# Squares kept in the decays, blocks aged and turned one step sooner, fewer zero products in a delta-rule decoder

**Profiler page.** How to read it: one execution, slowest core, us unless ns; L and a number is a source line. 1 busy time by engine, 2 the same in 40 slices (tenths; PEclk the granted TensorE clock), 3 DMA queues, 4 the chain that set the end, 5 groups by cost and what they waited for, 6 DMA issues and landing times. The chain is left out here.

```text
span 759.8 us, 11121 instructions; the slowest of 8 cores (746.7 to 759.8 us)
## 1 busy us (share of the span) xinstructions
PE 622.3 (82%) x3720; PEld 445.1 (59%) x3720; DVE 404.4 (53%) x1272; ACT 275.6 (36%) x790; POOL 213.0 (28%) x343
## 2 busy tenths in 40 slices
PE   3999997757887887887585898699789798099997
PEld 2777775434656555855373465488555554077775
DVE  3766674764797797288513475411264665232222
ACT  1666665305424415233303565421052373021110
POOL 0243337743586676081101290000100100000000
PEclk9999998586689577559695597889776899589999
DMA  4343421654221221021207910194000000000000
GB/s 115 126 146 126 146 91 66 131 88 111 85 78 61 83 80 60 29 82 44 97 0 122 201 43 2 49 334 200 0 1 1 1 1 1 26 1 0 1 2 14
DMA packets 29075, 54.08 MB, mean 71 GB/s; under 512 B 17973, under 2 KB 19895, under 8 KB 27960
## 3 DMA queue, kind: packets, MB, share of 16 engines
q1 hardware_dynamic: 29018, 53.37, 24.7%
HBM read 50.47 MB, written 1.44 MB: 68 GB/s over the span
## 5 line engine op out<-in xcount | busy, mean ns | idle before, releaser
L552 DVE SCALAR_TENSOR_TENSOR a_acc<-bank,a_scalars,a_acc 128x254 f32<-128x254 f32 (+2 forms) x144 | 59.2, 472 | 30.3 <-ACT a_acc L973 30.0
L1135 PE MATMUL bank<-a_xnT,a_wbuf 128*128 128x256 f32 x320 | 73.5, 385 | 0.0
L1135 PEld LDWEIGHTS bank<-a_xnT,a_wbuf 128*128 128x128 f32 x320 | 61.2, 193 | 9.5 <-issue 1.5
L1171 PEld LDWEIGHTS bank<-a_head,a_beta 128*128 128x128 f32 x256 | 46.3, 261 | 5.6 <-DVE a_head L724 3.7
L1171 PE MATMUL bank<-a_head,a_beta 128*128 128x128 f32 (+3 forms) x256 | 44.4, 334 | 1.5 <-DVE a_head L724 1.5
L2141 DVE TENSOR_TENSOR e_hidden<-e_gated,bank 128x256 f32<-128x256 f32 x28 | 11.8, 421 | 62.7 <-PE bank L2202 62.7
L2157 ACT ACTIVATE e_gated<-bank 128x256 f32<-128x256 f32 x28 | 10.8, 384 | 73.2 <-PE bank L2194 71.0
L787 POOL TENSOR_TENSOR a_head<-a_head,a_beta 128x256 f32<-128x256 f32 x16 | 13.0, 810 | 77.0 <-ACT a_head L991 77.0
L1210 PE MATMUL bank<-a_spread_near,a_xn 64*128 64x128 f32 (+1 forms) x128 | 25.7, 487 | 8.2 <-ACT a_xn L1032 7.3
L2208 PE MATMUL bank<-g_moe_down,e_hidden 128*128 128x256 f32 x112 | 31.4, 404 | 0.5 <-DVE e_hidden L2141 0.5
L2194 PE MATMUL bank<-e_xnT,w_moe_gate 128*128 128x256 f32 x112 | 30.2, 394 | 0.0
(11 more groups left out here) (319 smaller groups left out, 1504.2 us busy)
## 6 DMA issues: line engine op xcount, KB each, us to landing
a_rows<-near_groups SPq DMA_DIRECT2D x30, 512.0 KB, 4.1
a_wbuf<-in_a_w SPq DMA_DIRECT2D x16, 640.0 KB, 4.1
w_moe_gate<-in_e_wg SPq DMA_DIRECT2D x1, 3584.0 KB, 14.3
w_moe_up<-in_e_wu SPq DMA_DIRECT2D x1, 3584.0 KB, 24.9
g_moe_down<-in_e_wd SPq DMA_DIRECT2D x1, 3584.0 KB, 32.9
a_far_dots<-in_m_codes SPq DMA_DIRECT2D x8, 384.0 KB, 4.6
w_moe_gate<-in_m_scales SPq DMA_DIRECT2D x24, 128.0 KB, 9.8
a_dots<-in_a_wo SPq DMA_DIRECT2D x1, 2048.0 KB, 7.5
```

The costliest lines, as they stand in the source:

```text
L552: conv_step.rise(dve.scalar_tensor_tensor(acc[p][:, c, :, late:], bank[:, :, 0:T - late], scalar(h, 4 * c + j), acc[p][:, c, :, late:], AL ...
L1135: ins = pe.matmul(o, w[:, c, i * P:(i + 1) * P], xnT[:, c, :], start=(c == 0), stop=(c == KT - 1))
L1171: return pe.matmul(o, centring, rhs, start=first, stop=last)
```

**Starting point.**

| | us |
|---|---|
| time, median of 3 (lowest, highest) | 764.27 (761.81, 775.85) |
| profiled execution: its own time | 761.61 |
| profiled execution: span of the slowest core | 759.8 |
| spans of the 8 cores | 746.7 to 759.8 |
| busy in the span: TensorE, VectorE, ScalarE, GpSimd | 622.3, 404.4, 275.6, 213.0 |

**Reference program.**

```python
def step(S, xs):
    q_t, k_t, v_t, a_t, b_t = xs
    Sk = jnp.einsum('bhvk,bhk->bhv', S, k_t)
    S = a_t[..., None] * S - (b_t[..., None] * (Sk - v_t))[..., None] * k_t[:, :, None, :]
    o_t = jnp.einsum('bhvk,bhk->bhv', S, q_t)
    return (S, o_t)
...
o = _recurrence(q, k, v, a, beta)
mu = o.mean(-1, keepdims=True)
var = ((o - mu) ** 2).mean(-1, keepdims=True)
o = (o - mu) * lax.rsqrt(var + 1e-05) * ln_g + ln_b
g = jax.nn.sigmoid(x @ Wg.T).reshape(B_, T_, H, DV)
o = (o * g).reshape(B_, T_, H * DV)
return o @ Wo.T
```

**Patch.** The squares of a chunk are written over the decays of that chunk instead of into `dots`, and no longer wait for the far_dots transfers. Older blocks are aged one or two groups sooner and their packs turned one step sooner, with one pack at a time in block k = 2. At the end of a block the older sources' products in banks 6 and 7 come ahead of the waits for `q_lifted` and `reduced`. In block k = 2 (the third) no zeros are added. The prediction calls that block block 3, and the one before it block 2.

```diff
-        square = dots_flat[:, 5 * 8 * P:5 * 8 * P + CH * LANES]
...
+        def square_of(m):
+            return lanes_d[:, :, m * CH:(m + 1) * CH].rearrange("p l x -> p x l")
...
             if k == 1:
-                return {5: [(0, 0)], 6: [(0, 1)]}.get(g, [])
+                return {4: [(0, 0)], 5: [(0, 1)]}.get(g, [])
             if k == 2:
-                return {4: [(0, 0)], 5: [(0, 1)], 6: [(1, 0), (1, 1)]}.get(g, [])
+                return {3: [(0, 0)], 4: [(0, 1)], 5: [(1, 0)], 6: [(1, 1)]}.get(g, [])
...
                     if 0 < k < BLOCKS - 1:
-                        if x == 3:
+                        if x == 2:
                             age_block(k, 0)
-                        if k == 2 and x == 5:
+                        if k == 2 and x == 3:
                             age_block(k, 1)
-                    if x == 4 and k:
+                    if x == 5 and k:
                         gate_out(m - 2)
...
                 def squares(m):
-                    if m == 0:
-                        wait_far_laid(act)
-                    var_psum.wait(act, m)
-                    squared.rise(act.activation(square, p_o[m % 2][:, :], ACT.Square))
+                    squared.rise(act.activation(square_of(m), p_o[m % 2][:, :].rearrange("p (x l) -> p x l", l=LANES), ACT.Square))
...
-                def far(k, sources, first=0, last=LANES // PACK):
+                def far(k, sources, first=0, last=LANES // PACK, banks=range(PACK)):
                     for w in range(first, last):
-                        for r in range(PACK):
+                        for r in banks:
...
                     if level == 4:
+                        if k:
+                            far_laid[k + 1].wait(pe, 2 * (k + 1) * PACK)
+                            turn_free()
+                            far(k + 1, range(k), banks=(2, 3))
                         q_lifted.wait(pe, lifts_before(n + 1))
                         reduced.wait(pe, reduced_before(n))
                         if k:
-                            far_laid[k + 1].wait(pe, 2 * (k + 1) * PACK)
-                            turn_free()
-                            far(k + 1, range(k))
+                            far(k + 1, range(k), banks=(0, 1))
...
-                    if x in (1, 5, 6):
+                    if x in (1, 5, 6) and n // PER_BLOCK != 2:
                         add_zeros(n, N)
...
-                    var_psum.rise(pe.matmul(p_o[m % 2][:, :], g.ones[:, :], square, start=True, stop=True))
+                    var_psum.rise(pe.matmul(p_o[m % 2][:, :], g.ones[:, :], square_of(m), start=True, stop=True))
...
-                    if x in (4, 5, 6) or n == 1:
+                    if (x in (4, 5, 6) and k != 2) or n == 1:
                         add_zeros(n, 2 * N)
```

**Effect.** Slower: a run takes 1.2% more time than it did.

| | before | changed |
|---|---|---|
| time, median (15 runs each), us | 761.81 | 772.47 |
| ratio, 95% interval | | 1.0123 [1.0093, 1.0154] |
| profiled execution: its own time | 761.61 | 769.09 |
| span of the slowest core, median of the 8 | 759.8, 754.4 | 767.3, 761.1 |
| TensorE busy on the slowest core | 622.3 | 634.2 |

The change makes the kernel slower by 1.2%, where 1.2% faster was forecast. (The ratio leaves disturbed executions out; the medians hold them all.)

What follows compares the result with a forecast made beforehand. Bound by a chain from VectorE to TensorE to ScalarE and back, once per group of four tokens, no engine full. 764.3 - 6.5 + 1.5 - 3 - 1 = 755.3 us, range 747 to 763.

Steps and rivals of the forecast that it cites:

- The step that failed: Ends of third and second block: two banks' products ahead of the waits, turns no longer together; 2 and 1 us gained.
- The removed wait on the DMA transfers: First chunk's Square no longer waits for far_dots transfers: 8.4 us gained, 1.9 us lost again, net -6.5 us.
- the forecast 1.9 us of waiting for the next rows: After the removed wait, the next rows, issued behind the last far_dots transfers, land late and cost 1.9 us.
- The strided Square: Square written with a stride: 1.04 us against 0.60; of seven such increases about +1.5 us on the path.
- Zeros out of the third block: Six zero products leave the third block; a wide one took 1.06 us, but most fill waits: -1 us.
- The way to the slower side: GpSimd's earlier ageing delays lifted queries; TensorE without zeros gets the low clock for more of the third block: 768 us.
- its largest term: The wait of the first chunk's Square behind all far_dots transfers goes: net -6.5 us.
- its 2 us there: End of third block: two banks' products ahead of the waits, two turns no longer in one step; 2 us gained.

Runs made afterwards that it cites:

- the best kernel: The changed kernel with the older products in one run over four banks and the second block's packs turned at x = 5 and 6 again: ratio 0.9868.

**Why the prediction was wrong.**

Groups are the 32 steps of four tokens, eight to a block; stage times are medians of the 8 cores, and a ratio is the time over that of the kernel before.

- **The main cause of the slowdown.** The change runs the older blocks' products first for two banks and then for the other two, instead of over all four in turn. Bank and row group of the array go together in this kernel, so only two of four groups of 32 rows work at a time: 128 records went from 7.24 to 13.21 us at the low clock, and 64 from 2.01 to 3.40 us at the full. This split, put alone into the old kernel, made it slower by 1.33% [0.84, 1.82]; taken out of the changed one, it turned 1.0123 into 0.9942, some 14 us. The longer run itself is 7 to 9 us of that, an estimate from 6.0 us at the end of the third block and 1.4 to 2.6 at the end of the second; the rest came with the clock (a mean of 0.54 over the end of the third block with the split, 0.84 without), and why the clock follows is open.
- **The step that failed.** The prediction took the same edit as a gain of 2 us at the end of the third block and 1 us at the end of the second, since products of two banks go ahead of the waits. It counted when the products start, and took their duration as fixed. At the end of the third block TensorE had waited 0.77 us ahead of that run, and after the change it waited 0.77 us still; at the end of the second the 0.77 us went, and the run grew by 1.39. What was at stake was the run itself, 7.24 us, and its length rested on its order.
- **Row group or bank.** With the products run bank by bank, one row group at a time, the 128 records took 25.16 us at the low clock, against 7.24 over four, a factor of 3.5. The Trainium skill, "TensorE: Matmul & The Clock Gate", Part 3 (What overlaps and what doesn't), says that a weight load overlaps with running products only when its row group is another one. The trace goes with it: with one group, the starts of loads and products alternate, a pair each 213 ns, where four groups start four pairs in that time; how far a load and a product overlap can't be read, since the ends of the products are modelled. The factor that the Trainium skill has there for four tiles of 32 rows, with a wider moving operand (Measured speedup vs the span model), is 3.07. No run changed the row group without the bank, so that the bank has no part in it is not shown.
- **Earlier turning in the second block.** The prediction gave it no cost. A pack (the turned older block, which ScalarE copies) at the fifth group of the block made ScalarE wait 4.16 us ahead of 2.56 us of other work, with the copy that the next group needs behind both; VectorE waited 3.48 us. With the packs back in their old groups there, and the products in one run, the three groups from the fifth to the seventh took 20.4 us instead of 24.7, and the kernel 0.9868 of the time before. In the third block the old kernel had a pack at that place already, and the same three groups took 23.0 us there, against 19.8 in the second; that could have been read ahead.
- **The removed wait on the DMA transfers.** The size was right where it acts: 6.5 us forecast, 6.8 us measured (19.0 to 12.2), with the forecast 1.9 us of waiting for the next rows seen as 1.67. That it would stay won was wrong by itself: with the squares moved alone the time was 1.0021 [0.9989, 1.0054] of that before, and the recurrence as a whole took 223.4 us against 223.6. TensorE was granted less clock: 0.823 over the span, against 0.828, in the executions on one chip, and 0.56 over the end of the third block, against 0.68. By the Trainium skill, "TensorE: Matmul & The Clock Gate", Part 1 (What's actually happening), it is activity that releases the clock. Here removing an idle stretch lowered the mean, and in the changed kernel TensorE, busy for 37.5 of the 40 us from 303 to 343 us, stood at 0.50 all the while (core 1). The measurement decides. What sets the clock in such a stretch was not found.
- **The strided Square.** 1.04 us was forecast, 1.12 us measured. Of the 1.5 us that the prediction put on the path nothing can be seen in the second block's fifth to seventh group with the squares moved alone (19.8 us both times).
- **Zeros out of the third block.** 1 us was forecast, for the products themselves. With the zeros put back into the best kernel, the stage after the block's start (its second to fourth group) took 22.9 us against 20.2 and its end 22.6 against 17.8, with a lower clock both times (0.60 against 0.73, and 0.57 against 0.79), while the stage behind took 2.1 us less. The ratio moved from 0.9868 to 0.9935, but the intervals overlap and the two ran on different chips. The sign was right; that the size was too small is probable, not shown.
- **The way to the slower side** that the prediction named was late queries from GpSimd and a low clock, 768 us. The time was 772.47 us. The low clock was there (0.54 in place of 0.68 over the end of the third block), but not for the reason given, the missing zeros: with the zeros back it was lower, not higher. The late queries were small: in the recurrence TensorE waited 2.1 to 2.5 us in all for operations of GpSimd, against 1.2 to 2.2 before. The split was not among the ways.
- **What is left of the change.** Without the split and the earlier turn in the second block the kernel took 0.9868 of the time before, about what the prediction gave for the whole (755.3 of 764.3, 0.988). That the two are near is luck: the squares, its largest term, brought nothing by themselves, and the gain came with a higher clock at the end of the third block. The earlier ageing and turning in the third block, a part of its 2 us there, and the gate that GpSimd applies one group later were not measured alone.

**What to carry to other kernels.**

Where products of 32 rows of contraction run back to back, look at which rows follow each other before moving a part of them: a reorder that takes every second row group away nearly doubled the run here (7.24 to 13.21 us), and no wait of TensorE shows it, only the records per microsecond of a full engine (93 against 66 in 6 us). Before adding work to an engine that works in order, find what stands behind it there. A wait taken off TensorE on eight busy cores is a lead that must be followed to the end of the kernel, with the granted clock of each stage beside it.

**What the runs showed of the hardware.**

- The 32 x 64 products with 32-row weights took 57, 103 and 197 ns a record over four, two and one row groups (and as many banks) at 1.2 GHz, and 31 ns (3.92 us for 128) over four and 53 ns (3.40 us for 64) over two at 2.4 GHz.
- The clock at the end of the third block differed with what else was in the kernel: the 128 records took 3.9 us in 7 of 8 cores with the products in one run and no zeros, and in none with the squares moved alone.
- A core with a full TensorE can stay at the low level: with the split, 37.5 us of products in 40 us at 0.50 (core 1, 303 to 343 us).
- Cores of the same kernel and execution differ: before, four cores ran those 128 records in 3.92 us, three in 7.24 and one in 6.39.
